# A new order inside each slot of a software-pipelined attention stage: three small copies ahead of the last exponential, the output projection ahead of the transposes, queries in two buffers

## The chip, the core and the metric

The kernel runs on one core of a Trainium2 chip. Its time is the device time of one execution in microseconds. The engines are TensorE (PE in the profile, its weight loads PEld), VectorE (DVE), ScalarE (ACT), GpSimd (POOL) and SyncE (SP), each with an instruction stream of its own, executed in the order in which it is written. They meet only at semaphores.

## The reference, cut to what matters

64 blocks of 128 tokens, 256 channels, 16 heads of width 16: cross attention inside each block, with float32 accuracy, then a routed feed-forward layer with 8 experts, two of which serve each token.

```python
def xattn(x_q, x_kv, ...):
    q, k, v = x_q @ W_q.T + b_q, x_kv @ W_k.T + b_k, x_kv @ W_v.T + b_v
    scores = einsum('bhqd,bhkd->bhqk', split(q), split(k)) / sqrt(16)
    ctx = einsum('bhqk,bhkd->bhqd', softmax(scores), split(v))
    return merge(ctx) @ W_out.T + b_out

def ffn(x, ...):
    logits = x @ Wr + br;  top2 = top_k(logits, 2);  gates = softmax(top2 values)
    a, g = split(x @ W1[e] + b1[e]);  out_e = (silu(a) * g) @ W2[e] + b2[e]
    return sum over the two experts of gate * out_e

x = x + xattn(layernorm(x), ctx_1024, ...)
x = x + ffn(layernorm(x), ...)
```

## The kernel before

The program has two parts with a barrier between them: `attention` (to about 609 us of the trace), which also computes the routing and scatters each token's row to its experts' regions, and `experts`. The change lies wholly in `attention`.

`attention` handles one block of 128 tokens per slot. `run` (line 190) calls a prologue `before()` and then `slot(t)` for t = 0 to 69 on every engine; each engine has its own slot function, written by hand, and that order is all the scheduling there is. The work is pipelined over slots. In slot t TensorE does, in this order:

- `scores(t)` (line 302): the scores with queries in the partitions, into banks 0 to 3, only for their row maxima
- transposes of the normalized rows of block t-4 (line 378) into bank 7
- one quarter of the query and key projections of the next group of four blocks (`qk_proj`, 512 columns wide, bank 5)
- the output projection of block t-3 (`split3` with `ctxT_hi`), again into bank 7, once ScalarE has copied the transposes out of it
- every fourth slot the ranks of the routing (lines 400, 401), then the router logits of block t-4 (line 410)
- `scores_T(t-1)` (lines 316, 321): the scores again, keys in the partitions, minus the maximum, into banks 0 to 3; it needs the maxima of block t taken out of them first
- `v_proj(t+4)` into bank 7, the small transpose of the maxima of block t (line 424)
- `pv(t-1, b)` (line 337) for the four chunks b of four heads; chunk b needs its exponential. Between chunks 1 and 2 stands `to_T(t+9)` (line 266), the transpose of the normalized input of a later block into bank 6

A product of float32 accuracy is made of three products of `hi` and `lo` parts (lines 257, 258, 259, a helper, so all such products have these lines). ScalarE makes the `hi` part, VectorE or GpSimd the `lo` part.

ScalarE in slot t: `rows` of block t-4 (the second layer norm, line 530); in odd slots `ln1_norm` (484); the copy `xn_T` of the transposes (538); `qk_out` (464 for queries, 467 for keys); in the first slot of a group one small exponential of the gates (544); the four exponentials `exps(t-1, b)` (492); the copy of the transposed maxima (552, a DMA then spreads them); `ctxT_hi` of block t-2 (558); `v_rows` (475); `xT_hi` (446); in even slots `ctx_hi` (452).

VectorE in slot t: `ctx_by_token` of block t-2 (725, needs the last PV product); the four row maxima (595); minus the maximum in two bf16 parts (733, 739); `xT_lo(t+8)` (590); x2 of block t-3 (751); the normalized context (755) and its transpose (766); the logits (769); statistics and routing pieces, and every second slot the statistics of a later input block. GpSimd computes reciprocal square roots (811 to 814), `ctxT_lo` (887), x plus bias (869), the scatters (835, each an indirect DMA) and in odd slots `ctx_lo` (824).

The queries of channel half 0 are kept in three buffers (`qT0`, by group modulo 3), those of half 1 in two. Slots are counted below by q = t modulo 4, the place in the group.

Of the kernel before, what the change touches and what calls it, by code (L numbers as in the profile page):

```python
# [5 lines left out]
F32 = mybir.dt.float32  # L6
# [8 lines left out]
P = 128  # L15
# [59 lines left out]
def attention(nc, sem, bank, consts, ident, ones_bf, cm, s_const, s_carry, NB, NI, REG, xs,  # L75
# [17 lines left out]
    with ExitStack() as ctx:  # L93
# [14 lines left out]
        zero = sb("zero", [P, H], F32)  # L108
# [12 lines left out]
        qT0 = sb("q_T0", [P, 3, GB * P], F32)  # L121
        qT1 = sb("q_T1", [P, 2, GB * P], F32)
# [127 lines left out]
        def _(pe):  # L250
# [41 lines left out]
            def scores(t):  # L292
                g, par, sl = t // GB, (t // GB) % 2, slice((t % GB) * P, (t % GB + 1) * P)
                q_T = (qT0[:, g % 3, sl], qT1[:, g % 2, sl])
# [4 lines left out]
                for c in range(KC):  # L299
                    for b in range(NCH):  # L300
                        rows = slice(32 * b, 32 * (b + 1))
                        last = mm(bank[b][:, c * 2 * P:(c + 1) * 2 * P].rearrange("p (e n) -> p e n", e=2),  # L302
                                  q_T[c][rows, :], kT[rows, par, c, :, sl], start=True, stop=True)
# [3 lines left out]
            def scores_T(t):  # L307
                g, par, sl = t // GB, (t // GB) % 2, slice((t % GB) * P, (t % GB + 1) * P)
                q_T = (qT0[:, g % 3, sl], qT1[:, g % 2, sl])
# [7 lines left out]
                for r in range(HC):  # L317
                    c, e = r // 2, r % 2
                    for b in range(NCH):
                        rows = slice(32 * b, 32 * (b + 1))  # L320
                        last = mm(bank[b][:, r * P:(r + 1) * P], kT[rows, par, c, e, sl], q_T[c][rows, :],  # L321
# [19 lines left out]
            def before():  # L341
# [23 lines left out]
                to_T(LB, bank[6])  # L365

            def slot(t):
                q, g = t % GB, t // GB + 1
                if real(t):
                    scores(t)  # L370
                if real(t - 4):

                    pe.wait_ge(s_n2, count(t - 4))
                    pe.wait_ge(s_v, min(t + 4, NB))
                    if real(t - 4):
                        pe.wait_ge(s_x2, count(t - 4))
                    for c in range(KC):
                        last = nc.tensor.transpose(bank[7][:, c * P:(c + 1) * P],
                                                   xr[:, (t - 4) % LB, c * P:(c + 1) * P], ident)
# [7 lines left out]
                if real(t - 3):  # L387

                    pe.wait_ge(s_cl, count(t - 3))
                    pe.wait_ge(s_v, min(t + 4, NB))  # L390
                    if real(t - 4):
                        pe.wait_ge(s_nT, count(t - 4))
                    split3(bank[7][:, 0:D], [ch[:, c, :] for c in range(KC)], [cl[:, c, :] for c in range(KC)],
                           [w_hi[:, 3, c, :] for c in range(KC)], [w_lo[:, 3, c, :] for c in range(KC)]
                           ).then_inc(s_out, 1)
# [33 lines left out]
                if real(t + 9):  # L429
                    pe.wait_ge(s_xl, t + 9)  # L430
# [944 lines left out]
```

## Time and profile before

| | |
|---|---|
| runs shown | 1317.07, 1317.83, 1321.74 us; median 1317.83 |
| the profiled execution | 1321.74 us, of which the span of instructions is 1319.8 us |
| attention part | about 0 to 609 us of the span |
| steady slots of it | 100 to 480 us, PE 92 to 93% busy, DVE 90 to 91%, ACT 67%, POOL 62 to 65% |
| expert part | 609 to 1319 us |

The profile counts an engine as busy while an instruction is shown on it. Instructions that follow one another directly overlap by about a tenth of a microsecond, so what a row costs its engine in a full queue is the distance from start to start and not the duration shown. The idle time before a row is credited to the engine that released the last of the semaphores it waited for; where that engine had been done long before, another was the real one.

### The profile page before, as it was taken

How to read it: one execution, taken by the hardware profiler on the slowest of the kernel's cores; microseconds unless marked ns; L12 is line 12 of the kernel's file. 1: busy time of each engine (PE TensorE's matmuls, PEld its weight loads, DVE VectorE, ACT ScalarE, POOL GpSimd, SP SyncE). 2: the span in 40 equal slices, each digit the busy share in tenths (PEclk: the TensorE clock that was granted, in tenths of full speed). 3: DMA queues.
4: the chain of work that ended last, by engine and by line, in shares of the span. 5: the costliest groups of instructions: out<-in, count | busy, mean ns of one | idle time of the engine just before them, and what ended most of it. 6: DMA issues, size and time to landing. Idle time of an engine off the chain costs nothing.

```text
span 1319.8 us, 38223 instructions
## 1 busy us (share of the span) xinstructions
PE 1177.9 (89%) x12680; PEld 1044.8 (79%) x12681; DVE 1032.4 (78%) x2933; ACT 757.1 (57%) x1497; POOL 625.0 (47%) x729
## 2 busy tenths in 40 slices
PE   4999999999999999840499999999999999999986
PEld 3677777677777777530499999999999999999886
DVE  4788999999999988844478888888788887887763
ACT  4676666666666666422365555555655556555542
POOL 5245666666666665553034444344343443432323
PEclk9999999999999999955699999999999999999998
DMA  4122333333332322216667776767767677675653
GB/s 162 36 75 84 98 99 96 97 100 101 100 94 92 97 72 74 76 63 204 213 177 165 183 163 178 183 161 182 170 171 187 163 180 172 166 188 145 157 137 36
DMA packets 106958, 174.78 MB, mean 132 GB/s; under 512 B 13600, under 2 KB 82400, under 8 KB 106848
## 3 DMA queue, kind: packets, MB, share of 16 engines
q1 hardware_dynamic: 77808, 134.45, 32.0%
q0 software_dynamic: 26592, 36.46, 16.6%
q10 hardware_dynamic: 2448, 2.44, 0.6%
q8 instruction: 65, 1.06, 0.3%
q14 instruction: 45, 0.37, 0.1%
HBM read 125.17 MB, written 47.60 MB: 131 GB/s over the span
## 4 chain that ended last, share of the span: by engine, by line
PE 41%; DMA 8%; issue 2%; POOL 1%; SPq 1%; DVE 0%; ACTq 0%; ACT 0%; POOLq 0%; DVEq 0%
PE bank L1065 8%; PE bank L1066 8%; PE bank L1067 8%; DMA out_rows<-y_gated,block_tokens 6%; PE bank L1080 4%; PE bank L1081 4%; PE bank L1082 4%; PE bank L1054 2%; DMA w_raw<-in_L_ffn_W 1%; PE bank L1083 1%; POOL out_rows L1313 1%; SPq L1014 0%; DMA routed_rows<-block_rows 0%; DVE act L1268 0%; ACTq L988 0%
## 5 line engine op out<-in xcount | busy, mean ns | idle before, releaser
L1313 POOL DMA_INDIRECT out_rows<-y_gated,block_tokens x142 | 267.1, 1881 | 438.0 <-DVE y_gated L1283 340.6
L1065 PE MATMUL bank<-block_T_hi,w_hi 128*128 128x256 f32 x1136 | 332.0, 292 | 11.7 <-DVE block_T_lo L1258 11.7
L1066 PE MATMUL bank<-block_T_lo,w_hi 128*128 128x256 f32 x1136 | 319.8, 282 | 0.0
L1067 PE MATMUL bank<-block_T_hi,w_lo 128*128 128x256 f32 x1136 | 319.6, 281 | 0.0
L1065 PEld LDWEIGHTS bank<-block_T_hi,w_hi 128*128 128x128 f32 x1136 | 217.2, 191 | 13.6 <-DVE block_T_lo L1258 9.6
L1066 PEld LDWEIGHTS bank<-block_T_lo,w_hi 128*128 128x128 f32 x1136 | 216.9, 191 | 0.0
L1067 PEld LDWEIGHTS bank<-block_T_hi,w_lo 128*128 128x128 f32 x1136 | 216.1, 190 | 0.0
L1151 ACT ACTIVATE act_hi<-act 128x512 fp32r<-128x512 f32 x142 | 89.8, 632 | 196.1 <-DVE act L1268 196.1
L492 ACT ACTIVATE probs_T<-bank 128x512 f32<-128x512 f32 x256 | 132.1, 603 | 97.5 <-PE bank L321 97.5
L1268 DVE SCALAR_TENSOR_TENSOR act<-bank,block_b,silu_a 128x256 f32<-128x256 f32 x284 | 124.3, 479 | 68.2 <-PE bank L1067 60.8
L1241 DVE TENSOR_TENSOR w_lo<-w_raw,w_hi 128x1024 fp32r<-128x1024 f32 x142 | 167.9, 1223 | 11.8 <-ACT w_hi L1128 11.4
L595 DVE TENSOR_REDUCE row_max<-bank 128x4 f32<-128x512 f32 x256 | 158.6, 681 | 20.0 <-PE bank L302 20.0
L1143 ACT ACTIVATE silu_a<-bank,block_b 128x256 f32<-128x256 f32 x284 | 119.2, 471 | 84.7 <-PE bank L1067 82.7
L1080 PE MATMUL bank<-w_hi,act_hi 128*128 x568 | 165.7, 292 | 0.0
L1081 PE MATMUL bank<-w_lo,act_hi 128*128 x568 | 159.8, 281 | 0.0
L1082 PE MATMUL bank<-w_hi,act_lo 128*128 x568 | 159.7, 281 | 0.0
L1128 ACT ACTIVATE w_hi<-w_raw 128x1024 fp32r<-128x1024 f32 x142 | 141.4, 1043 | 11.0 <-DMA w_raw<-in_L_ffn_W 11.0
L835 POOL DMA_INDIRECT routed_rows<-rows,dest_i x128 | 127.6, 997 | 39.1 <-issue 30.0
L1080 PEld LDWEIGHTS bank<-w_hi,act_hi 128*128 128x128 f32 x568 | 107.9, 190 | 0.1
L1274 DVE TENSOR_TENSOR act_lo<-act,act_hi 128x512 fp32r<-128x512 f32 x142 | 98.3, 693 | 12.0 <-ACT act_hi L1151 2.9
L1082 PEld LDWEIGHTS bank<-w_hi,act_lo 128*128 128x128 f32 x568 | 107.3, 189 | 0.0
L1081 PEld LDWEIGHTS bank<-w_lo,act_hi 128*128 128x128 f32 x568 | 107.3, 189 | 0.0
(159 smaller groups left out, 2501.0 us busy)
## 6 DMA issues: line engine op xcount, KB each, us to landing
w_raw<-in_L_ffn_W SPq DMA_DIRECT2D x71, 1024.0 KB, 6.3
block_rows<-routed_rows SPq DMA_DIRECT2D x71, 272.0 KB, 3.3
x_in<-in_x SPq DMA_DIRECT2D x64, 128.0 KB, 2.3
ctx_T<-in_ctx SPq DMA_DIRECT2D x16, 512.0 KB, 3.6
x_res<-in_x SPq DMA_DIRECT2D x64, 128.0 KB, 2.7
out_rows<-x SPq DMA_DIRECT2D x64, 128.0 KB, 2.2
w_raw<-in_L_ffn_W SPq DMA_DIRECT2D x8, 512.0 KB, 7.7
out_rows<-y_gated,block_tokens POOLq DMA_INDIRECT x142, 4.3
```

The costliest lines, as they stand in the source:

```text
L492: nc.scalar.activation(pT[:, b, :], bank[b][:, :], ACT.Exp, scale=SCALE).then_inc(s_exp, 1)
L595: V.tensor_reduce(mx[:, t % 2, HC * b:HC * (b + 1)], bank[b][:, :].rearrange("p (h k) -> p h k", h=HC), AX_X, ALU.max).then_inc(s_mx, 1)
L835: G.indirect_dma_start(out=xs[:, :], out_offset=bass.IndirectOffsetOnAxis(ap=dsti[:, (t // GB) % 2, t % GB, k:k + 1], axis=0), in_=xr[:, t ...
L1065: mm(dst, w1h[:, k, c, at:at + P], xh[:, k, c, :], start=(c == 0), stop=False)
L1066: mm(dst, w1h[:, k, c, at:at + P], xl[:, k, c, :], start=False, stop=False)
L1067: last = mm(dst, w1l[:, k, c, at:at + P], xh[:, k, c, :], start=False, stop=(c == KC - 1))
L1080: mm(dst, h, w2h[:, bass.ds(at, D)], start=(c == 0), stop=False)
L1081: mm(dst, h, w2l[:, bass.ds(at, D)], start=False, stop=False)
L1082: mm(dst, l, w2h[:, bass.ds(at, D)], start=False, stop=False)
L1128: nc.scalar.activation(w1h[:, u % 2, c, :], w1r[:, u % 2, c, :], ACT.Copy).then_inc(s_w1h, 1)
L1241: V.tensor_tensor(w1l[:, u % 2, c, :], w1r[:, u % 2, c, :], w1h[:, u % 2, c, :].bitcast(F32), ALU.subtract).then_inc(s_w1l, 1)
L1313: nc.gpsimd.indirect_dma_start(out=out[:, :], out_offset=bass.IndirectOffsetOnAxis(ap=tk[:, u % U, t:t + 1], axis=0), in_=yg[:, u % 2, t, ...
```

## The change

Five edits, all in the slots.

1. TensorE: the output projection of block t-3 moves up, to stand right after `scores(t)`; the transposes of block t-4 come behind it and go to bank 6 instead of bank 7. Bank 6 is shared with `to_T`, so both wait until the other's contents have been taken out.
2. `to_T`, `xT_hi` and `xT_lo` work on block t+8 in slot t. Before it was t+9 for the first two and t+8 for the last. So `xT_lo` now follows in the same slot; it moves from behind the maxima to the end of VectorE's slot. The prologue no longer transposes block 8.
3. ScalarE: `v_rows`, the copy of the maxima and `ctxT_hi` move from behind the fourth exponential to places before the third and the fourth.
4. The queries are kept in two buffers per half. The copy of the first query half of a group (q = 0) now waits until `scores_T` of the same slot is done, where before that of a group earlier was enough.
5. `minus_max` high part: one-source `tensor_scalar` instead of `scalar_tensor_tensor` with a tile of zeros.

```diff
-        qT0 = sb("q_T0", [P, 3, GB * P], F32)
-        qT1 = sb("q_T1", [P, 2, GB * P], F32)
+        qT = sb("q_T", [P, 2, KC, GB * P], F32)
...
             def slot(t):
                 q, g = t % GB, t // GB + 1
                 if real(t):
                     scores(t)
+                if real(t - 3):
+
+                    pe.wait_ge(s_cl, count(t - 3))
+                    pe.wait_ge(s_v, min(t + 4, NB))
+                    split3(bank[7][:, 0:D], [ch[:, c, :] for c in range(KC)], [cl[:, c, :] for c in range(KC)],
+                           [w_hi[:, 3, c, :] for c in range(KC)], [w_lo[:, 3, c, :] for c in range(KC)]
+                           ).then_inc(s_out, 1)
                 if real(t - 4):
 
                     pe.wait_ge(s_n2, count(t - 4))
-                    pe.wait_ge(s_v, min(t + 4, NB))
-                    if real(t - 4):
-                        pe.wait_ge(s_x2, count(t - 4))
+                    pe.wait_ge(s_xl, min(t + 8, NB))
+                    if real(t - 5):
+                        pe.wait_ge(s_nT, count(t - 5))
                     for c in range(KC):
-                        last = nc.tensor.transpose(bank[7][:, c * P:(c + 1) * P],
+                        last = nc.tensor.transpose(bank[6][:, c * P:(c + 1) * P],
...
-                if real(t - 3):
-
-                    pe.wait_ge(s_cl, count(t - 3))
-                    pe.wait_ge(s_v, min(t + 4, NB))
-                    if real(t - 4):
-                        pe.wait_ge(s_nT, count(t - 4))
-                    split3(bank[7][:, 0:D], [ch[:, c, :] for c in range(KC)], [cl[:, c, :] for c in range(KC)],
...
-                if real(t + 9):
-                    pe.wait_ge(s_xl, t + 9)
-                    to_T(t + 9, bank[6])
+                if real(t + 8):
+                    if real(t - 4):
+                        pe.wait_ge(s_nT, count(t - 4))
+                    pe.wait_ge(s_xl, t + 8)
+                    to_T(t + 8, bank[6])
...
                 act.wait_ge(s_qk, GB * g + o + 1)
-                if o == 0 and g >= 3:
-                    act.wait_ge(s_st, GB * (g - 2) * NCH)
-                if o > 0 and g >= 2:
+                if o == 0 and g >= 2:
                     act.wait_ge(s_st, GB * (g - 1) * NCH)
...
                 if real(t - 1):
-                    for b in range(NCH):
-                        exps(t - 1, b)
+                    exps(t - 1, 0)
+                    exps(t - 1, 1)
+                if real(t + 4):
+                    v_rows(t + 4, bank[7])
                 if real(t):
                     act.wait_ge(s_mt, count(t))
...
+                if real(t - 1):
+                    exps(t - 1, 2)
                 if real(t - 2):
                     act.wait_ge(s_cT, count(t - 2))
...
                     nc.scalar.activation(ch[:], cT[:], ACT.Copy).then_inc(s_ch, 1)
-                if real(t + 4):
-                    v_rows(t + 4, bank[7])
-                if real(t + 9):
-                    xT_hi(t + 9, bank[6])
+                if real(t - 1):
+                    exps(t - 1, 3)
+                if real(t + 8):
+                    xT_hi(t + 8, bank[6])
...
-                    V.scalar_tensor_tensor(nm[:, 0, :], mx[:, t % 2, :], -1.0, zero[:], ALU.mult, ALU.add).then_inc(s_nmh, 1)
+                    V.tensor_scalar(nm[:, 0, :], mx[:, t % 2, :], -1.0, None, ALU.mult).then_inc(s_nmh, 1)
...
-                if real(t + 8):
-                    xT_lo(t + 8, bank[6])
                 u = t - 3
...
                 if q == 0 and real(t - 8):
                     carry(t - 8, 3)
+                if real(t + 8):
+                    xT_lo(t + 8, bank[6])
```

How the instructions stand on the engines. ScalarE, a slot with q = 0, from the copy of the transposes on, before (probs_T are the exponentials, minus_max_T the maxima, ctxT_hi the context's high part, v_ones the values, t_hi the input's high part):

```order
L538 ACTIVATE xn_T<-bank 128x256 [waits logits_done,xn2_T_done]
L464 ACTIVATE q_T<-bank,consts 128x512 [waits scoresT_done,qk_proj_done]
L544 ACTIVATE gate_exp<-gate_diff 128x4 [waits gate_diff_done]
L492 ACTIVATE probs_T<-bank 128x512 [waits pv_done,scoresT_done] x4
L552 ACTIVATE minus_max_T<-bank 32x128 [waits max_rows_loaded0,max_T_done]
L558 ACTIVATE ctxT_hi<-ctx_norm_T 128x256 [waits out_proj_done,ctx_norm_T_done]
L475 ACTIVATE v_ones<-bank 128x16x16 [waits pv_done,v_proj_done]
L446 ACTIVATE t_hi<-bank 128x2x128 [waits xT_done]
```

The same stretch in the changed program:

```order
L528 ACTIVATE xn_T<-bank 128x256 [waits logits_done,xn2_T_done]
L455 ACTIVATE q_T<-bank,consts 128x512 [waits scoresT_done,qk_proj_done]
L534 ACTIVATE gate_exp<-gate_diff 128x4 [waits gate_diff_done]
L483 ACTIVATE probs_T<-bank 128x512 [waits pv_done,scoresT_done] x2
L466 ACTIVATE v_ones<-bank 128x16x16 [waits pv_done,v_proj_done]
L544 ACTIVATE minus_max_T<-bank 32x128 [waits max_rows_loaded0,max_T_done]
L483 ACTIVATE probs_T<-bank 128x512 [waits pv_done,scoresT_done]
L552 ACTIVATE ctxT_hi<-ctx_norm_T 128x256 [waits out_proj_done,ctx_norm_T_done]
L483 ACTIVATE probs_T<-bank 128x512 [waits pv_done,scoresT_done]
L440 ACTIVATE t_hi<-bank 128x2x128 [waits xT_done]
```

Three copies have moved in between the exponentials, in every slot. The query copy keeps its place and the names of its waits, but the count of `scoresT_done` that it asks for is four blocks higher.

TensorE at the start of a slot, before:

```order
L302 MATMUL bank<-k_T_by_parity,q_T 128x256 x8
L378 MATMUL bank<-consts,rows 128x128 x2
L257 MATMUL bank<-t_hi,w_hi 128x512
L258 MATMUL bank<-t_lo,w_hi 128x512
L259 MATMUL bank<-t_hi,w_lo 128x512
L257 MATMUL bank<-t_hi,w_hi 128x512
L258 MATMUL bank<-t_lo,w_hi 128x512
L259 MATMUL bank<-t_hi,w_lo 128x512
L257 MATMUL bank<-w_hi,ctxT_hi 128x256
```

and in the changed program:

```order
L300 MATMUL bank<-k_T_by_parity,q_T 128x256 x8
L256 MATMUL bank<-w_hi,ctxT_hi 128x256
L257 MATMUL bank<-w_lo,ctxT_hi 128x256
L258 MATMUL bank<-w_hi,ctxT_lo 128x256
L256 MATMUL bank<-w_hi,ctxT_hi 128x256
L257 MATMUL bank<-w_lo,ctxT_hi 128x256
L258 MATMUL bank<-w_hi,ctxT_lo 128x256
L381 MATMUL bank<-consts,rows 128x128 x2
L256 MATMUL bank<-t_hi,w_hi 128x512
```

The six products of the output projection (ctxT_hi, ctxT_lo) have moved ahead of the transposes (rows) and the query and key projection (512 columns).

VectorE around the maxima, before:

```order
L725 STREAM_TRANSPOSE ctx_by_token<-bank 128x512
L595 TENSOR_REDUCE row_max<-bank 128x4 x4
L733 SCALAR_TENSOR_TENSOR minus_max<-row_max,zero 128x16
L736 RECIPROCAL recip_sum<-ctx_by_token 128x16
L739 SCALAR_TENSOR_TENSOR minus_max<-row_max,minus_max 128x16
L590 TENSOR_TENSOR t_lo<-bank,t_hi 128x2x128
L751 TENSOR_TENSOR x<-bank,x_res_bo 128x256
```

and in the changed program, from the last instruction of the slot before:

```order
L584 TENSOR_TENSOR t_lo<-bank,t_hi 128x2x128
L719 STREAM_TRANSPOSE ctx_by_token<-bank 128x512
L589 TENSOR_REDUCE row_max<-bank 128x4 x4
L727 TENSOR_SCALAR minus_max<-row_max 128x16
L730 RECIPROCAL recip_sum<-ctx_by_token 128x16
L733 SCALAR_TENSOR_TENSOR minus_max<-row_max,minus_max 128x16
L743 TENSOR_TENSOR x<-bank,x_res_bo 128x256
```

The low part of the input (t_lo) has moved from behind the maxima to a place before the context's transpose of the next slot, and the first of the two minus_max steps has one source.

## Rows read from the trace of the kernel before

**Rows 1.** Busy time of each engine in a steady stretch, with granted clock and DMA.

```profile
200.00:300.00 100.00, 92.39 (x1291) 70.72 (x1287) 90.61 (x328) 67.56 (x157) 65.22 (x107) 1.00 0.30 96
```

**Rows 2.** Waits of PE, 60 to 500 us: us in total, times, longest.

```profile
PE bank L337 <- ACT probs_T L492: 12.0, 21, 0.6
PE bank L378 <- ACT rows L530: 11.7, 26, 0.5
PE bank L257 <- ACT xn_T L538: 4.9, 12, 0.4
```

**Rows 3.** Timeline of PE, one slot with q = 0: start, us, operation.

```profile
330.12 1.15 PE L302 MATMUL bank<-k_T_by_parity,q_T 32*128 32x256 f32 x16
...
334.01 0.40 PE L316 MATMUL bank<-minus_max_rows,ones_bf 2*128 2x512 bf16 x4
...
335.23 0.39 PE L257 MATMUL bank<-w_hi,t_hi 128*128 128x256 f32 x1
...
337.19 0.68 PE L337 MATMUL bank<-probs_T,v_ones 128*32 128x128 f32 x16
337.80 0.50 PE L302 MATMUL bank<-k_T_by_parity,q_T 32*128 32x256 f32 x4
```

**Rows 4.** Timeline of PE, the starts of the slots with q = 1 and 2.

```profile
303.68 1.15 PE L302 MATMUL bank<-k_T_by_parity,q_T 32*128 32x256 f32 x16
...
313.31 1.15 PE L302 MATMUL bank<-k_T_by_parity,q_T 32*128 32x256 f32 x16
```

**Rows 5.** Timeline of ACT in the slot of rows 3.

```profile
333.06 0.69 ACT L464 ACTIVATE q_T<-bank,consts 128x512 f32<-128x512 f32 x1 [1.00 <-PE bank L259]
...
335.33 2.06 ACT L492 ACTIVATE probs_T<-bank 128x512 f32<-128x512 f32 x4 [1.49 <-PE bank L321]
337.25 0.26 ACT L552 ACTIVATE minus_max_T<-bank 32x128 bf16<-32x128 bf16 x1
337.41 0.40 ACT L558 ACTIVATE ctxT_hi<-ctx_norm_T 128x256 fp32r<-128x256 f32 x1
337.71 0.36 ACT L475 ACTIVATE v_ones<-bank 128x256 f32<-128x256 f32 x1
337.98 0.36 ACT L446 ACTIVATE t_hi<-bank 128x256 fp32r<-128x256 f32 x1
```

**Rows 6.** Timeline of DVE and POOL in a slot with q = 1.

```profile
308.84 1.96 DVE L755 TENSOR_TENSOR ctx_norm<-ctx_by_token,recip_sum 128x128 f32<-128x128 f32 x2
...
309.16 1.28 POOL L824 TENSOR_TENSOR t_lo<-ctx_T,t_hi 128x512 fp32r<-128x512 f32 x1
...
311.46 0.17 DVE L651 TENSOR_TENSOR rank_base<-bank,consts 128x32 f32<-128x32 f32 x1
```

**Rows 7.** Timeline of PE, end of the prologue and slots 0 and 1.

```profile
27.24 1.10 PE L358 MATMUL bank<-w_in,ctx_by_token 128*128 128x256 f32 x4 [0.75 <-ACT v_ones L475]
30.86 0.41 PE L266 MATMUL bank<-consts,xn 128*128 128x128 f32 x2 [2.52 <-ACT xn L484]
...
36.66 1.15 PE L302 MATMUL bank<-k_T_by_parity,q_T 32*128 32x256 f32 x16
...
40.45 0.40 PE L316 MATMUL bank<-minus_max_rows,ones_bf 2*128 2x512 bf16 x4 [1.05 <-DVE row_max L595]
...
44.23 1.15 PE L302 MATMUL bank<-k_T_by_parity,q_T 32*128 32x256 f32 x16
```

**Rows 8.** Timeline of PE and POOL, slot 63 and the last slots.

```profile
553.70 1.15 PE L302 MATMUL bank<-k_T_by_parity,q_T 32*128 32x256 f32 x16
...
577.97 0.55 PE L257 MATMUL bank<-w_hi,ctxT_hi 128*128 128x256 f32 x1 [0.56 <-ACT xn_T L538]
...
584.48 1.03 POOL L835 DMA_INDIRECT routed_rows<-rows,dest_i  x1 [1.30 <-DMA routed_rows<-rows,dest_i]
```

**Rows 9.** Timeline of POOL and DVE, last routing step.

```profile
590.31 0.96 POOL L835 DMA_INDIRECT routed_rows<-rows,dest_i  x1 [0.30 <-issue]
...
590.62 0.16 DVE L677 TENSOR_SCALAR token_f<-token_f 128x4 f32<-128x4 f32 x1
```

More of the change, by code:

```diff
@@ L107, in attention @@
         mhalf = sb("minus_half", [P, 2], F32)
-        zero = sb("zero", [P, H], F32)
+        zero = sb("zero", [P, 2], F32)
         x_in = sb("x_in", [P, LB, D], F32)
@@ L292, in scores @@
             def scores(t):
-                g, par, sl = t // GB, (t // GB) % 2, slice((t % GB) * P, (t % GB + 1) * P)
-                q_T = (qT0[:, g % 3, sl], qT1[:, g % 2, sl])
+                par, sl = (t // GB) % 2, slice((t % GB) * P, (t % GB + 1) * P)
                 if t % GB == 0:
@@ L302, in scores @@
                         last = mm(bank[b][:, c * 2 * P:(c + 1) * 2 * P].rearrange("p (e n) -> p e n", e=2),
-                                  q_T[c][rows, :], kT[rows, par, c, :, sl], start=True, stop=True)
+                                  qT[rows, par, c, sl], kT[rows, par, c, :, sl], start=True, stop=True)
                         if c == KC - 1:
@@ L307, in scores_T @@
             def scores_T(t):
-                g, par, sl = t // GB, (t // GB) % 2, slice((t % GB) * P, (t % GB + 1) * P)
-                q_T = (qT0[:, g % 3, sl], qT1[:, g % 2, sl])
+                par, sl = (t // GB) % 2, slice((t % GB) * P, (t % GB + 1) * P)
                 pe.wait_ge(s_mrow[t % 2], pairs(t, 32))
@@ L320, in scores_T @@
                         rows = slice(32 * b, 32 * (b + 1))
-                        last = mm(bank[b][:, r * P:(r + 1) * P], kT[rows, par, c, e, sl], q_T[c][rows, :],
+                        last = mm(bank[b][:, r * P:(r + 1) * P], kT[rows, par, c, e, sl], qT[rows, par, c, sl],
                                   start=False, stop=(r == HC - 1))
@@ L364, in before @@
                 pe.wait_ge(s_xl, LB)
-                to_T(LB, bank[6])
             def slot(t):
@@ L386, in slot @@
                     qk_proj(g, q, bank[5])
-                if real(t - 3):
-                    pe.wait_ge(s_cl, count(t - 3))
-                    pe.wait_ge(s_v, min(t + 4, NB))
-                    if real(t - 4):
-                        pe.wait_ge(s_nT, count(t - 4))
-                    split3(bank[7][:, 0:D], [ch[:, c, :] for c in range(KC)], [cl[:, c, :] for c in range(KC)],
-                           [w_hi[:, 3, c, :] for c in range(KC)], [w_lo[:, 3, c, :] for c in range(KC)]
-                           ).then_inc(s_out, 1)
                 if q == 1 and real(t - 9):
@@ L519, in before @@
                 ln1_norm(LB)
-                xT_hi(LB, bank[6])
                 act.wait_ge(s_chi, 2 * KC)
```

7 lines of the change are left out of this document (2 added, 5 removed).

## The prediction, made before the changed kernel was run

> **What bounds the kernel now.** The change lies in the attention part, so I read only that part's stages. The table by stretches comes first: in a steady 100 us PE is busy 92.4 and DVE 90.6 us at full granted clock [rows 1], so both are nearly full and a slot (one block) can only win what PE idles. The list of waits says how much that is: three kinds, on the last stage's exponentials, on `rows`, on `xn_T`, 28.6 us together in some 52 slots [rows 2]. The timeline then shows that they fall unevenly. A slot with q = 0 runs from 330.12 to 337.80, 7.68 us, and PE has no gap in it [rows 3]; one with q = 1 takes 9.63 (303.68 to 313.31) [rows 4]; the whole group of four takes 337.80 - 303.68 = 34.12, so the two others share 16.81. I write X for the start of `scores` in a slot and V for the start of `v_proj`. In rows 3, X to V is 335.23 - 330.12 = 5.11, V to the next X is 2.57. So the longer slots hold some 1.5 to 1.9 us of waiting each, and short ones none.
>
> **The change, first half of the slot (X to V).** The output projection no longer stands behind the copy `xn_T`, and the transposes no longer right behind the scores, where `rows` was late. Both waits (16.6 us in all [rows 2]) should go, since `rows` gets 0.7 us more and `xn_T` has the whole query and key projection to be done in. No product is added: every slot then needs the 5.11 of rows 3 (5.17 with the rank products). Next bound in line: `scores_T` needs the maxima. In slot 1, where PE waits for them, they allow it 40.45 - 36.66 = 3.79 after X [rows 7]; the order of work brings PE there at 334.01 - 330.12 = 3.89 [rows 3]. Cover 0.10.
>
> **Second half (V to the next X).** Here the three copies count. The exponentials start 0.10 after V (335.33 against 335.23 [rows 3, 5]). From start to start an exponential costs (2.06 - 0.60)/3 = 0.486, with 0.60 the duration of one (the whole of four is 2.06), a copy behind an exponential starts 337.25 - 335.33 - 3 x 0.486 = 0.46 after it; the maxima's copy costs 0.16, `ctxT_hi` 0.30, `v_rows` 0.27 [rows 5]. In the new order the fourth exponential starts at V + 0.10 + 0.486 + 0.46 + 0.27 + 0.16 + 0.46 + 0.30 = V + 2.24 and ends at V + 2.84. Before, it ended at V + 0.10 + 2.06 = V + 2.16, just ahead of the last PV chunk, so nothing showed. Now that chunk waits. It takes 0.30 (two take 337.80 - 337.19 = 0.61 [rows 3]), and the hand-over I take as 0.12, between nothing and 0.2: the next X is at V + 3.26, not 2.57. The slot becomes 5.11 + 3.26 = 8.37. That is 0.69 more where PE had no gap, and about 0.1 to 1.3 less where it had.
>
> For the long slots the waits on VectorE must be out of the way too. In q = 1 PV waited for `rank_base`, ending 311.63, because `ctx_norm` took 1.96 us beside GpSimd's `ctx_lo` [rows 6]. With `xT_lo` gone from between, VectorE reaches `ctx_norm` about 0.33 earlier in its slot, but GpSimd's step keeps its place behind ScalarE's `ctxT_hi` and two scatters, so I expect the collision to stay. `rank_base` would end 0.2 to 0.3 later on the clock than the fourth exponential likes: 0.1 more, 8.52 for q = 1 with the ranks. In q = 3 it ends in time.
>
> The query buffers: at q = 0 the copy must now wait for `scores_T`, so it stands before the exponentials at the worst moment. Its start-to-start cost is its 0.69 less the overlap of 0.1 = 0.58 [rows 5]; the small gate exponential goes with it (about 0.1), 0.03 for waiting on the last chunk instead of the first. So q = 0 takes 8.37 + 0.71 = 9.08. Before, it was hidden in a wait of 1 us on ScalarE.
>
> The group: 9.08 + 8.52 + 2 x 8.37 = 34.34, against 34.12. The waits removed are paid back by those added.
>
> `xT_lo` at the end of the slot waits for `xT_hi`, that is for ScalarE's last step, V + 3.07, 0.19 before the next X. It ends at X + 0.37, `ctx_by_token` (0.70) lets the maxima start at X + 1.0; the scores let them start at X + 1.17. Covered by 0.17. The `tensor_scalar` costs what the step before it cost, or 0.03 less, on VectorE only: nothing.
>
> **Sum over the 62 slots from 1 to 62.** Before: 553.70 - 36.66 = 517.04 [rows 7, 8]. After: slot 1 (bound by the maxima to V, 3.79 + 1.22 = 5.01, no `ctxT_hi` yet, so 2.96 behind it) 7.97; slots 2 and 3 5.01 + 3.26 = 8.27 each; 14 groups of 34.34 = 480.8; slots 60 to 62, with no values and no input to copy, 7.57 as slot 1 was (44.23 - 36.66 [rows 7]) plus the copies left, 0.16 + 0.30: 8.03 each, 24.1. Together 529.4: **+12.4**. Slots 63 and 64 +0.6.
>
> **Start.** PE sat 2.52 us before transposing block 8 [rows 7], and this is gone from the prologue. Slot 0 can start at 28.34, when line 358 ends, and is bound by the maxima (maxima's small transpose at X + 4.1, 0.5 behind it), so slot 1 starts at about 33.0, not 36.66: **-3.6**. Nothing gained would be the other bound.
>
> **End.** The last blocks drain through a chain with PE almost idle: output projection, x2, second norm, rows, scatter. The last projection started at 577.97, behind transposes of the block before and its copy [rows 8]; in the new order it goes ahead. I reckon 1.2 us earlier for block 62 and 2.5 for block 63, and GpSimd's last scatters, which run one behind the other from 584.48, 2.6 to 4.4 earlier. I take **-3.5**, with 0 and -4.8 as ends.
>
> Sum: 12.4 + 0.6 - 3.6 - 3.5 = +5.9. The profiled execution took 1321.74, 1.9 more than its span, so it would be 1327.6; it was the slowest of the three, and on the median of 1317.83 I predict **1324 us**. The expert part keeps its time.
>
> **Rivals.** *(a) The chain over three engines slips.* Slower by more: fourth exponential, `xT_hi`, `xT_lo`, `ctx_by_token`, maxima, `scores_T`. Its covers are 0.17 and 0.10, 0.27 in all. If each of four hand-overs costs 0.1 more than I gave, 0.13 to 0.17 is left over in some 60 slots: +10, **1334**. For it: VectorE is 90% full. Against: in a group's first slot there is more room.
>
> *(b) The copies hide between the exponentials.* Faster: if the three cost only half of their 0.73, a slot is 8.0 and a group 34.34 - 4 x 0.37 = 32.9, 14 groups save 21, and the result is +5.9 - 22 = -16, **1302**. It breaks even at 0.09 less per slot (5.9 / 63), and is faster by over half a per cent from 0.2 less. Against it: every pair of neighbours in rows 5 keeps the same overlap of 0.1, whatever the kinds.
>
> *(c) The steady slots come out even or the ends win more*: waits and copies cancel fully, and the sum is within 3 us of nothing, **1318**.
>
> *(d) The one-source step stalls beside scatters.* VectorE's `tensor_scalar` falls among GpSimd's scatters in two slots of four; a pair of scatters takes 0.96 + 0.30 + 0.96 = 2.2 [rows 9], and a step that falls into its first half and waited for its end would be some 1.35 late, x2 with it, and `v_proj`, which needs x2 0.7 before it is held up, would slip 0.7 twice in a group: 13 x 1.4 = +18, **1342**. In the trace a `tensor_scalar` of 128x4 that ran inside a scatter took its usual 0.16 [rows 9]. The Trainium skill (SBUF — State Buffer, Who interferes with whom) says that `tensor_scalar` can enter a mode that takes both ports, and that it and GpSimd then block each other for a whole instruction. By that rule case (d) is what happens; rows 9 do not agree with it, for an operand of another size.
>
> The same section says that the order of issue decides who blocks, and that a VectorE instruction with two SBUF inputs contends with a GpSimd one that reads SBUF. The 1.96 us of rows 6 agree. By it, if `ctx_norm` got ahead of `ctx_lo`, VectorE would have 1.5 us more in two slots of four; PV would still wait for the fourth exponential, and the sum stays.
>
> **How the numbers follow.** What a measurement of this kernel can tell from no change is about 0.5%, 6.6 us: 1311.2 to 1324.4. My forecast has 0.52, with a range of its own of 1318 to 1330 (0.1 us per slot either way is 6 us), and is split in half by the bound of 1324.4. (a) 0.18, (d) 0.07, (b) 0.11, (c) 0.12. So slower 0.26 + 0.18 + 0.07 = 0.51, faster 0.11, the same 0.38. The range leaves out (b) and (d): 1311 to 1336.
>
> **What would show it.** Right: the steady stretch has a period of 34.3 per group, with slots of 9.1, 8.5, 8.4, 8.4 instead of 7.7, 9.6, 7.7, 9.1; PE's waits are on the exponentials in nearly every slot and gone from `rows` and `xn_T`; slot 1 starts at about 33. Wrong: waits of `scores_T` on the maxima or of the transposes on `xT_lo` (a), slots of 8.0 (b), a `tensor_scalar` far above 0.2 us (d).

## The result, and the profile after

The change makes the kernel slower: 1358.31 us median (1355.37 to 1360.23, 4 runs) against 1319.19 (4 runs beside it), ratio 1.0293, 95% interval 1.0266 to 1.0322. The prediction of 1324 us has the sign right and misses the size by 34 us; the time lies outside its range. Rather more than half of the loss, 21.4 of 39 us, comes from a collision between two engines that the forecast took to stay as it was; without it the change would still be slower.

The steady stretch of the table after the change, to hold against [rows 1] (in the changed kernel, `L256` to `L258` are the products of hi and lo parts, `L300` the scores, `L334` PV, `L589` the maxima, `L727` the negation, `L743` x2, `L747` `ctx_norm`, `L818` `ctx_lo`, `L829` the scatter):

```profile
200.00:300.00 100.00, 90.08 (x1231) 67.03 (x1227) 86.53 (x309) 62.71 (x145) 58.80 (x98) 1.00 0.28 93
```

The waits of PE from 60 to 500 us, against [rows 2]:

```profile
PE bank L256 <- DVE x L743: 17.5, 20, 1.0
PE bank L334 <- ACT probs_T L483: 16.6, 55, 0.4
PE bank L334 <- DVE rank_base L645: 1.8, 9, 0.2
```

And the starts of a slot with q = 0, the one after it and the next, in the timeline of PE, against [rows 3, 4]:

```profile
346.60 0.71 PE L300 MATMUL bank<-k_T_by_parity,q_T 32*128 32x256 f32 x8
...
355.87 0.50 PE L300 MATMUL bank<-k_T_by_parity,q_T 32*128 32x256 f32 x4
...
365.26 0.50 PE L300 MATMUL bank<-k_T_by_parity,q_T 32*128 32x256 f32 x4
```

The waits on `rows` and `xn_T` are gone, as forecast, and PV waits for the exponentials in nearly every slot, also as forecast. But a new wait leads the list: `v_proj` waits for x2, 20 times, up to 1.0 us. The slot with q = 0 takes 355.87 - 346.60 = 9.27 and the one with q = 1 takes 365.26 - 355.87 = 9.39. Read off in the same way, the steady group is 9.27, 9.40, 8.43, 9.40 = 36.5 us. The forecast was 9.08, 8.52, 8.37, 8.37 = 34.34. So two slots of four are 0.9 to 1.0 longer than forecast, the other two are close. (In the slot with q = 1 the wait on x2 is some 0.8, in the one with q = 3 0.96.)

Here is one such slot (q = 3, PE 337.20 to 346.60), all engines:

```profile
335.91 0.40 ACT L552 ACTIVATE ctxT_hi<-ctx_norm_T 128x256 fp32r<-128x256 f32 x1
...
337.20 1.15 PE L300 MATMUL bank<-k_T_by_parity,q_T 32*128 32x256 f32 x16
...
340.38 0.97 POOL L829 DMA_INDIRECT routed_rows<-rows,dest_i  x1 [0.30 <-issue]
...
340.88 1.82 DVE L727 TENSOR_SCALAR minus_max<-row_max 128x16 bf16<-128x16 f32 x1
...
341.37 1.29 POOL L818 TENSOR_TENSOR t_lo<-ctx_T,t_hi 128x512 fp32r<-128x512 f32 x1
...
342.91 0.43 DVE L743 TENSOR_TENSOR x<-bank,x_res_bo 128x256 f32<-128x256 f32 x1
343.25 0.48 DVE L747 TENSOR_TENSOR ctx_norm<-ctx_by_token,recip_sum 128x128 f32<-128x128 f32 x2
...
343.39 0.39 PE L256 MATMUL bank<-w_hi,t_hi 128*128 128x256 f32 x1 [0.96 <-DVE x L743]
```

The first step of the negated maxima takes 1.82 us instead of 0.17 and ends within 0.05 of GpSimd's `ctx_lo` (342.70 against 342.66). x2 stands two small steps behind it, and `v_proj` behind x2: 0.96 us of PE idle. `ctx_norm`, which in the kernel before took 1.96 beside `ctx_lo` [rows 6], now takes its free 0.48. The stall has not grown. It has moved from a step behind x2 to a step ahead of it. The groups of both steps over 60 to 560 us say the same (busy us, mean ns), first before, then after:

```profile
L755 DVE TENSOR_TENSOR ctx_norm<-ctx_by_token,recip_sum 128x128 f32<-128x128 f32 x120 | 61.9, 556 | 0.0
L733 DVE SCALAR_TENSOR_TENSOR minus_max<-row_max,zero 128x16 bf16<-128x16 f32 x60 | 12.0, 199 | 2.1
```

```profile
L727 DVE TENSOR_SCALAR minus_max<-row_max 128x16 bf16<-128x16 f32 x56 | 44.1, 788 | 1.9
L747 DVE TENSOR_TENSOR ctx_norm<-ctx_by_token,recip_sum 128x128 f32<-128x128 f32 x112 | 27.1, 282 | 0.0
```

**Why it moved.** Measured from the start of the slot's `scores`, with the kernel before in the slot of [rows 4, 6], which has q = 1: there `ctx_lo` stood at 309.16 - 303.68 = 5.48. In the change it stands at 341.37 - 337.20 = 4.17, in both odd slots. It comes 1.31 earlier. Its step hangs on GpSimd's `ctxT_lo`, and that on ScalarE's `ctxT_hi` of the slot before, now 1.29 ahead of the next `scores` (335.91). These lines of the kernel before show 0.40 (303.28), and the negation 4.12 after `scores` (307.80), 1.36 ahead of `ctx_lo`:

```profile
303.28 0.40 ACT L558 ACTIVATE ctxT_hi<-ctx_norm_T 128x256 fp32r<-128x256 f32 x1
...
307.80 0.17 DVE L733 SCALAR_TENSOR_TENSOR minus_max<-row_max,zero 128x16 bf16<-128x16 f32 x1
```

In the change the negation stands at 3.68 (340.88), 0.49 ahead of `ctx_lo`. The third edit put `ctxT_hi` ahead of an exponential and made the slot end later; both bring GpSimd's work ahead against the next slot's start, by 1.29 - 0.40 = 0.89 of the 1.31. The rest is a wait of 0.35 of GpSimd on VectorE's input statistics in the slot with q = 1, which is gone. In the slots with q = 3 the kernel before had `ctx_lo` at 326.08 - 321.00 = 5.08 and the negation at 324.68 - 321.00 = 3.68: there GpSimd's side alone moved, by 0.91.

The kernel before shows the same collision once, in slot 55: the two-source step took 1.63 us with `ctx_lo` 0.29 behind it.

```profile
495.30 1.63 DVE L733 SCALAR_TENSOR_TENSOR minus_max<-row_max,zero 128x16 bf16<-128x16 f32 x1
...
495.59 1.29 POOL L824 TENSOR_TENSOR t_lo<-ctx_T,t_hi 128x512 fp32r<-128x512 f32 x1
```

### The profile page after: what moved, and what is told of

Its sections match the earlier page's. It is cut to its first block, busy times and chain, and to the rows that moved or that the text cites. A ratio compares the mean times of both kernels' runs of the same rounds, so it can differ in the third digit from the quotient of the medians.

```text
span 1355.5 us, 38180 instructions
## 1 busy us (share of the span) xinstructions
PE 1200.4 (89%) x12680; PEld 1051.9 (78%) x12681; DVE 1040.6 (77%) x2933; ACT 760.7 (56%) x1497; POOL 624.3 (46%) x729
## 4 chain that ended last, share of the span: by engine, by line
PE 40%; DMA 7%; issue 2%; POOL 1%; SPq 1%; DVE 0%; ACTq 0%; ACT 0%; POOLq 0%; DVEq 0%
PE bank L1059 8%; PE bank L1060 8%; PE bank L1061 8%; DMA out_rows<-y_gated,block_tokens 5%; PE bank L1074 4%; PE bank L1075 4%; PE bank L1076 4%; PE bank L1048 2%; DMA w_raw<-in_L_ffn_W 1%; PE bank L1077 1%; POOL out_rows L1307 1%; SPq L1008 0%; DMA routed_rows<-block_rows 0%; ACTq L982 0%; DVE act L1262 0%
## 5 line engine op out<-in xcount | busy, mean ns | idle before, releaser
L589 DVE TENSOR_REDUCE row_max<-bank 128x4 f32<-128x512 f32 x256 | 158.9, 682 | 18.1 <-PE bank L300 18.1
L483 ACT ACTIVATE probs_T<-bank 128x512 f32<-128x512 f32 x256 | 142.6, 584 | 32.9 <-PE bank L318 29.9
L829 POOL DMA_INDIRECT routed_rows<-rows,dest_i x128 | 127.6, 997 | 39.1 <-issue 30.0
L334 PE MATMUL bank<-probs_T,v_ones 128*32 128x128 f32 x2048 | 104.4, 291 | 33.7 <-ACT probs_T L483 25.0
L805 POOL TENSOR_TENSOR ln_minus_mean<-zero,ln_mean_var 128x1 f32<-128x1 f32 (+1 forms) x96 | 19.9, 207 | 191.0 <-DVE ln_var_eps L774 176.0
```

The lines of the kernel that those rows point to most:

```text
L483: nc.scalar.activation(pT[:, b, :], bank[b][:, :], ACT.Exp, scale=SCALE).then_inc(s_exp, 1)
L589: V.tensor_reduce(mx[:, t % 2, HC * b:HC * (b + 1)], bank[b][:, :].rearrange("p (h k) -> p h k", h=HC), AX_X, ALU.max).then_inc(s_mx, 1)
L829: G.indirect_dma_start(out=xs[:, :], out_offset=bass.IndirectOffsetOnAxis(ap=dsti[:, (t // GB) % 2, t % GB, k:k + 1], axis=0), in_=xr[:, t ...
```

## The experiments

All times are medians, ratios are against the kernel before, run in the same sequence on the same chip. Over the sequences the median of the kernel before lies between 1319.2 and 1321.4 us, so a difference between times of two sequences is uncertain by some 2 us.

**Form or place.** The first run undoes edit 5 alone.

```diff
-V.tensor_scalar(nm[:, 0, :], mx[:, t % 2, :], -1.0, None, ALU.mult)
+V.scalar_tensor_tensor(nm[:, 0, :], mx[:, t % 2, :], -1.0, zero[:], ALU.mult, ALU.add)
```

> The changed kernel with one edit undone: the high part of minus the maximum is made by scalar_tensor_tensor with a tile of zeros again. Theory P (place): the 1.82 us of that step in every second slot come from where it now stands, half a us ahead of GpSimd's ctx_lo, and any form that reads two SBUF tensors (this one, or the low part behind it) is held up the same; the stall stays ahead of x2, the group of four slots keeps 36.5 us, and the time stays within 3 us of 1358. Theory F (form): only the one-source form takes both ports and is held up; then both steps pass in under 0.2 us, the collision falls on the normalized context behind x2, the group takes 34.5 and the time is 1358 - 14 x 2 = 1330, or 1326 as first predicted.

Measured: 1356.46 us, ratio 1.0263 (1.0244 to 1.0281). The slots keep 9.26, 9.41, 8.41, 9.40, and the two-source step takes as long at the same place:

```profile
176.34 0.97 POOL L829 DMA_INDIRECT routed_rows<-rows,dest_i  x1 [0.30 <-issue]
...
176.83 1.82 DVE L727 SCALAR_TENSOR_TENSOR minus_max<-row_max,zero 128x16 bf16<-128x16 f32 x1
...
177.32 1.28 POOL L818 TENSOR_TENSOR t_lo<-ctx_T,t_hi 128x512 fp32r<-128x512 f32 x1
```

For the hold beside `ctx_lo` the form doesn't matter. The mirror image, edit 5 alone in the kernel before:

> The kernel before with one edit alone: the high part of minus the maximum by one-source tensor_scalar. There this step stands 1.4 us ahead of ctx_lo, inside a scatter. Theory P: it passes in under 0.4 us and the time stays within 3 us of 1319. Theory F (as the rival in the prediction had it): it is held up by the scatters and ctx_lo until these end, 2.7 us, in two slots of four, x2 and v_proj behind it: +10 to +25 us.

Measured: 1321.6 us over 10 runs, ratio 1.0004 (0.9991 to 1.0016). Edit 5 is worth nothing, as the prediction said. But this pair shows that the form does matter beside a scatter. In slot 56 the step starts 0.58 into a scatter in both kernels. With two sources it takes its usual 0.18; with one source 0.37, up to the scatter's end (first before, then this run):

```profile
503.19 0.97 POOL L835 DMA_INDIRECT routed_rows<-rows,dest_i  x1 [0.30 <-issue]
503.77 0.18 DVE L733 SCALAR_TENSOR_TENSOR minus_max<-row_max,zero 128x16 bf16<-128x16 f32 x1
```

```profile
503.71 0.97 POOL L835 DMA_INDIRECT routed_rows<-rows,dest_i  x1 [0.30 <-issue]
504.29 0.37 DVE L733 TENSOR_SCALAR minus_max<-row_max 128x16 bf16<-128x16 f32 x1
```

Started 0.68 or 0.69 in, with no `ctx_lo` behind, the one-source step took 0.26 (5 times here) and the two-source step 0.17 or 0.18 (in the kernel before and with a late `ctx_lo`). It is a second, smaller hold, and it costs PE nothing here.

**Take the collision away.** In two runs `ctx_lo` goes to the end of GpSimd's slot, in the change and in the kernel before.

```diff
-                if q % 2 == 1 and real(GB * (g + 1)):
-                    ctx_lo(g + 1, q // 2)
...
                     G.tensor_tensor(cl[:], cT[:], ch[:].bitcast(F32), ALU.subtract).then_inc(s_cl, 1)
+                if q % 2 == 1 and real(GB * (g + 1)):
+                    ctx_lo(g + 1, q // 2)
```

> The changed kernel, and GpSimd's ctx_lo moved from behind the scatters to the end of its slot, behind ctxT_lo; the same work. Theory P: no VectorE step with two SBUF inputs meets ctx_lo any more; no step of minus_max above 0.4 us, slots of 9.2, 8.5, 8.4, 8.4, group 34.5 instead of 36.5: 14 x 2 = 28 less, 1330. If scatters alone hold up the one-source form as long (theory F), a stall of up to 1 us shows at minus_max in some slots, with less gain, 1340 to 1350. If neither is the cause, 1358.

> The kernel before, and only GpSimd's ctx_lo moved to the end of its slot. If the collision with ctx_norm (1.96 us in two slots of four) is what makes the slots with q = 1 and 3 long, they fall from 9.63 and 9.12 to about 8.8 and 8.4: 1.5 per group, 14 groups, -21 us, 1298. If the waits on rows and xn_T bound these slots anyway, under 5 us.

Measured: 1336.88 us, 1.0124 (1.0104 to 1.0144), for the change; 1304.98, 0.9879 (0.9857 to 0.9902), for the kernel before. Both are some 7 us above what was expected, and the mechanism holds: the expectations counted the gain in 14 groups, but the collision fills both odd slots in only 10 of them (groups 3 to 12), in both kernels. From slot 4 to slot 60 the gain is 505.96 - 485.62 = 20.3 instead of 28, and 15.0 instead of 21. In the change the slots become 9.26, 8.58, 8.43, 8.43 = 34.70, and the wait on x2 has left the list. That group is the prediction's 34.34 but for 0.36. In the kernel before the group goes from 34.12 to 7.68 + 8.99 + 7.69 + 8.44 = 32.80: its collision had not been harmless either. The collision costs the change 21.4 us and the kernel before some 16.

This run also separates `ctx_lo` from the scatter beside it. The scatters still stand there, and all 46 negations (one-source) that ran inside one took 0.17 or 0.18, about half of them at the very offset (0.50 after its start) at which the step took 1.82 with `ctx_lo` behind:

```profile
312.30 0.96 POOL L829 DMA_INDIRECT routed_rows<-rows,dest_i  x1 [0.30 <-issue]
...
312.80 0.17 DVE L727 TENSOR_SCALAR minus_max<-row_max 128x16 bf16<-128x16 f32 x1
```

**The other side, and in between.** Two more places for `ctx_lo` in the change: ahead of both scatters, beside the maxima, which read PSUM; and between the two scatters.

> The changed kernel with ctx_lo moved to the other side of its collision: ahead of the two scatters instead of behind them, so that it runs beside VectorE's maxima, which read PSUM. Theory (only VectorE steps with an operand in SBUF are held; the maxima are not): the maxima keep 2.48 us for four, the negation 0.17 although scatters now start later, slots as in the kernel with late ctx_lo (9.26, 8.58, 8.43, 8.43), 1337 us. Rival (any VectorE step beside ctx_lo is held up): the maxima take about 1.3 longer in q = 1 and q = 3 and the transposed scores wait for them, 1365 us or more.

> The changed kernel with ctx_lo between the two scatters instead of behind them, so that it starts about 1.2 us earlier and has run for some 0.7 us when the negation of the maxima comes. It asks how long the hold is. Theory (the step is held until ctx_lo ends, no longer): tensor_scalar of 0.7 to 0.8 us in q = 1 and q = 3 instead of 1.82, x2 late by 0.6 at most, which PE's room ahead of x2 nearly hides, slots of 9.3, 8.6, 8.4, 8.5 and 1338 to 1341 us. Rival (a collision costs its 1.65 us wherever the step meets ctx_lo): 1.8 us again, slots of 9.4, 1358 us. Rival (a step that comes after ctx_lo has begun gets through at once): 0.17 us, 1337 us.

Measured: 1338.63 us (1.0135, 1.0096 to 1.0175) and 1334.14 (1.0117, 1.0082 to 1.0152). With `ctx_lo` first, it lay wholly inside 24 sets of four maxima, and these took 2.48 or 2.49 us each, as without it (the row here has three of the four). The negation now meets a scatter alone, 0.58 after its start:

```profile
310.44 1.89 DVE L589 TENSOR_REDUCE row_max<-bank 128x4 f32<-128x512 f32 x3 [0.23 <-PE bank L300]
...
310.91 1.29 POOL L818 TENSOR_TENSOR t_lo<-ctx_T,t_hi 128x512 fp32r<-128x512 f32 x1
...
312.37 1.04 POOL L829 DMA_INDIRECT routed_rows<-rows,dest_i  x1 [0.17 <-issue]
...
312.95 0.43 DVE L727 TENSOR_SCALAR minus_max<-row_max 128x16 bf16<-128x16 f32 x1
```

It is held to that scatter's end (312.95 + 0.43 = 313.38; 312.37 + 1.04 = 313.41), so a scatter alone holds the one-source step, but in its last half microsecond only. With `ctx_lo` in between, the negation comes 0.76 into it:

```profile
311.95 1.30 POOL L818 TENSOR_TENSOR t_lo<-ctx_T,t_hi 128x512 fp32r<-128x512 f32 x1
...
312.71 0.57 DVE L727 TENSOR_SCALAR minus_max<-row_max 128x16 bf16<-128x16 f32 x1
```

Held to the end of `ctx_lo` again (313.28 and 313.25) and no longer; at 0.57 the step takes a third of the 1.82, and slots of 8.56 and 8.42 show none of it, since PE's room ahead of x2 covers it. The expectation had 0.7 to 0.8 because it added the step's own 0.17 to what was left of `ctx_lo`; the held step ends with it. The rivals of a fixed price and of no price fall.

**The query buffers** (edit 4 undone, nothing else; three buffers for the first half again, with its old waits).

```diff
-qT = sb("q_T", [P, 2, KC, GB * P], F32)
+qT0 = sb("q_T0", [P, 3, GB * P], F32)
+qT1 = sb("q_T1", [P, 2, GB * P], F32)
```

> The changed kernel with three buffers again for the query half that is copied at q = 0 (edit on the query buffers undone, nothing else). Theory (the copy that waits for the transposed scores ahead of the exponentials is what makes the q = 0 slot 0.84 us longer than the q = 2 slot): q = 0 goes from 9.27 to 8.43, the other slots keep 9.40, 8.43, 9.40, 14 groups save 11.8 us: 1346 us. Rival (the copy's own time on ScalarE counts, not its wait): q = 0 stays at 9.2 or more, 1357 us.

Measured: 1347.5 us, 1.0191 (1.0143 to 1.0238). q = 0 goes from 9.27 to 8.42, the rest stays. Edit 4 costs 10.8 us.

**ScalarE's order** (edit 3 undone), with `ctx_lo` at the slot's end so that the collision doesn't cover it; then the same with three query buffers; then the exponentials together and `ctx_lo` where the change has it.

```diff
-                if real(t - 1):
-                    exps(t - 1, 0)
-                    exps(t - 1, 1)
-                if real(t + 4):
-                    v_rows(t + 4, bank[7])
+                if real(t - 1):
+                    for b in range(NCH):
+                        exps(t - 1, b)
...
+                if real(t + 4):
+                    v_rows(t + 4, bank[7])
                 if real(t + 8):
                     xT_hi(t + 8, bank[6])
```

> The changed kernel with GpSimd's ctx_lo at the end of its slot (1336.9 us) and, besides, the four exponentials of ScalarE together again, followed by mT, ctxT_hi, v_rows, xT_hi (edit on ScalarE's order undone). Theory S (the three copies ahead of the last exponential are all that holds PV): from the start of v_proj to the next scores 2.57 instead of 3.26, slots q = 2 and q = 3 of 7.74, group of 32.0 instead of 34.7, 1295 us. Rival L (the last step of VectorE, xT_lo, becomes the bound, since xT_hi is now ScalarE's last copy and ends some 0.4 us later against the next scores): maxima start 0.3 to 0.4 late in each slot, slots of 8.1, group of 33.3, 1314 us, and scores_T waits for the maxima.

> As the kernel with late ctx_lo and the exponentials together, and three query buffers besides: of the change only the order on PE, the bank of the transposes, x of eight blocks ahead and the place of xT_lo are left. Theory S: 12 us less than that kernel, 1283 us, with q = 0 as long as q = 2. Rival L: also 12 us less, from 1314 to 1302. Rival Q (with the exponentials together the query copy hides in ScalarE's slack): no difference between the two kernels.

> The changed kernel with the four exponentials together again and ctx_lo at its usual place. It asks whether the collision comes back to the first step of the negated maxima. Theory (place alone decides, and the place follows from the distance between ctxT_hi of the slot before and the next scores): ctxT_hi ends 0.1 to 0.2 later than in the change and the next slot starts 0.7 earlier, so the negation stands some 1.3 us ahead of ctx_lo as in the kernel before and is not hit; ctx_norm is, and costs PE little: 0 to 18 us above the kernel with late ctx_lo, and the tensor_scalar of 0.17 us everywhere. Rival (once xT_lo has left its place the negation is hit whatever the distance): tensor_scalar of 1.8 us at q = 1 and q = 3, 20 to 28 us above that kernel.

Measured: 1303.3 us (0.9854, 0.9807 to 0.9902), 1294.26 (0.9796, 0.9753 to 0.9838) and 1329.15 (1.0061, 1.0038 to 1.0083).

The first lies between the two theories: slots of 7.91 (q = 0: 8.77), where S said 7.74 and L 8.1. Against the run with late `ctx_lo`, 1336.9, edit 3 costs 33.6 us, 0.52 per slot. The second is 9 us faster and not 12, and q = 0 is as long as q = 2 (7.91); but the slot with q = 1 grew from 7.91 to 8.21, which takes back part of the gain.

The third is the check on the place. The negation is free again, and `ctx_norm` is hit as in the kernel before (compare 556 and 199 above):

```profile
L743 DVE TENSOR_TENSOR ctx_norm<-ctx_by_token,recip_sum 128x128 f32<-128x128 f32 x118 | 61.7, 563 | 0.0
L723 DVE TENSOR_SCALAR minus_max<-row_max 128x16 bf16<-128x16 f32 x59 | 12.0, 203 | 2.0
```

`ctx_lo` stands 1.05 behind the negation, against 0.49 in the change. So the theory of the place holds, and its price was wrong. It allowed 18 us above the first run, and it is 25.9, which is inside the rival's 20 to 28; what rules the rival out is the free negation. A late `ctx_norm` is paid for by PV, in q = 1 and q = 3 (9.23 and 9.12 against 7.9):

```profile
PE bank L334 <- ACT probs_T L483: 15.8, 24, 1.1
PE bank L334 <- DVE rank_base L641: 13.8, 11, 1.5
```

**What is left.** On top of the run of 1294.26: `xT_hi` ahead of `v_rows`; then also `ctx_lo` ahead of the scatters. (Both also put back a wait ahead of `v_proj` that only the first blocks meet.)

```diff
-                if real(t + 4):
-                    v_rows(t + 4, bank[7])
                 if real(t + 8):
                     xT_hi(t + 8, bank[6])
+                if real(t + 4):
+                    v_rows(t + 4, bank[7])
```

> The kernel with late ctx_lo, the exponentials together and three query buffers (1294.3 us, slots 8.21 and three times 7.91), with ScalarE's last two copies of the slot swapped: xT_hi now ahead of v_rows. Theory L (what makes its slots 7.91 and not the 7.74 of PE's own work is the chain xT_hi, xT_lo, ctx_by_token, maxima): xT_hi ends 0.23 earlier, slots of 7.74, some 55 slots save 0.17 each, 1285 us. Rival (PE's own work is already the bound, the 0.17 is its products): the slots stay at 7.91, 1294 us. Rival (the output projection, which waits for v_rows, gets late): slots above 7.91.

> The kernel with xT_hi ahead of v_rows, with ctx_lo ahead of the scatters instead of at the slot's end. If beside the maxima ctx_lo costs nothing and at the slot's end it had delayed the second norm's small steps or ctxT_lo, this is the fastest: 1280 to 1285 us. If place does not matter as long as ctx_lo is away from the negation and ctx_norm: the same time as that kernel within 3 us.

Measured: 1285.89 us (0.9722, 0.9685 to 0.9759) and 1288.64 (0.9747, 0.971 to 0.9783). The slots are 7.75 three times and 8.15 with the ranks, so the 0.17 was the chain `xT_hi`, `xT_lo`, `ctx_by_token`, maxima, as theory L has it. The place of `ctx_lo` makes no difference as long as it meets neither the negation nor `ctx_norm`. The first of the two is the fastest kernel of this study, 2.8% below the kernel before and 5.3% below the change. PE in its steady stretch:

```profile
200.00:300.00 100.00, 99.40 (x1430) 76.68 (x1432) 88.49 (x359) 73.26 (x170) 69.25 (x115) 1.00 0.33 106
```

## Why the prediction missed, point by point

**First half of the slot, 5.11.** Right. The waits on `rows` and `xn_T` are gone, and PE shows none on the maxima; V (the start of `v_proj`) is reached in time wherever x2 is.

**Second half, 3.26.** Right for the change: the slots with q = 2 take 8.43 against 8.37, and PV waits for the exponentials 55 times. The price of edit 3 on its own is 0.52 per slot and not 0.69, because with the exponentials together `xT_hi` comes later and its chain takes 0.17 of it; with `xT_hi` ahead of `v_rows` the whole 0.69 is there (8.43 against 7.75).

**Query buffers, 9.08 for q = 0.** Nearly: 9.27, 0.19 more than the sum gave.

**q = 1 and q = 3: the step that failed.** It was "GpSimd's step keeps its place behind ScalarE's `ctxT_hi` and two scatters, so I expect the collision to stay", and "In q = 3 it ends in time". `ctx_lo` does keep its place behind `ctxT_hi`; but `ctxT_hi` had itself been moved 0.9 towards the slot's start by edit 3, and the working followed only VectorE's side (0.33 earlier). Both sides had to be placed against the same start of `scores`. Then `ctx_lo` comes 0.49 behind the negation, where it hits a step ahead of x2. That is 9.40 instead of 8.52 and 8.37, 0.88 + 1.03 = 1.9 per group, and with 0.25 from the other two slots the 2.2 of 36.5 - 34.34.

**Rival (d)** was nearest, and the sign of being wrong that showed was its own, a `tensor_scalar` far above 0.2 us. The step held, the slack of 0.7 ahead of `v_proj` (held 1.65, paid 0.96 in q = 3) and the twice per group are as it said. Its reason, the one-source form beside a scatter, is real but small: such a step is held to the scatter's end (0.37 instead of 0.18), and at the offset of the change, 0.50, the scatter alone holds nothing. The 1.82 us come from `ctx_lo` and hit either form. The argument against it, [rows 9], was read from a step 0.31 into a scatter with nothing behind it on GpSimd. It was true of that place and said nothing about `ctx_lo`, nor about the scatter's second half. The Trainium skill (SBUF — State Buffer, Who interferes with whom) lets a `tensor_scalar` contend in its two-port mode and a step with two SBUF inputs contend with a GpSimd operation that reads SBUF; the trace agrees beside `ctx_lo`, where both forms were held for 1.8 us. The order of the recorded starts did not tell who is held: the negation started 0.49 ahead of `ctx_lo`, `ctx_norm` in [rows 6] 0.32 ahead, and both waited.

**The sum.** From the start of slot 4 to that of slot 60 the change takes 563.50 - 57.54 = 505.96, forecast 480.8: +25.2. (That is less than 14 groups of 2.2, as the full collision falls in groups 3 to 12 only.) Slots 60 to 62 take 25.74, forecast 24.1: +1.6, and these run partly at the lower clock (below). Slots 1 to 3 take 24.46, forecast 24.51. **Start**: slot 1 begins at 33.08, -3.6 as forecast. **End**: the second step that failed. From the start of slot 63 to the expert part it was 609.12 - 553.70 = 55.42 and is 647.22 - 589.24 = 57.98, +2.6 where the forecast had 0.6 - 3.5 = -2.9. The expert part took 2.4 less, which nothing in the change explains. The run with `ctx_lo` late tells what these misses come to without the collision: slots 4 to 59 take 485.62, still 4.8 over the forecast, slots 60 to 62 take 27.65, and the time of 1336.9 lies 13 us over the forecast, just past its outer range of 1311 to 1336. Slots 1 to 62 together are +39.1 instead of +12.4, and -3.6 + 39.1 + 2.6 - 2.4 = 35.7, which is what the spans differ by (1355.5 - 1319.8).

The end gains nothing from an earlier output projection. The last scatters follow one another on GpSimd from its own last `ctxT_lo` and not from the last projection. That projection now starts 0.78 behind this step instead of 1.99 (614.90 and 577.97), and in both kernels the expert part starts 33.1 us after the step all the same:

```profile
575.98 0.72 POOL L887 TENSOR_TENSOR ctxT_lo<-ctx_norm_T,ctxT_hi 128x256 fp32r<-128x256 f32 x1
...
609.12 0.95 POOL L1304 MEMSET bias_parts<- 128x1024 uint32 x1 [3.23 <-POOLq L93]
```

```profile
614.12 0.72 POOL L881 TENSOR_TENSOR ctxT_lo<-ctx_norm_T,ctxT_hi 128x256 fp32r<-128x256 f32 x1
...
647.21 0.95 POOL L1298 MEMSET bias_parts<- 128x1024 uint32 x1 [3.20 <-POOLq L93]
```

And that step comes 2.6 later after the start of slot 63 (24.88 against 22.28). What shows in its stretch is the lower clock: the sixteen score products of slot 63 took 2.09 us, against 1.15 in [rows 8]. The table by stretches has the granted clock as the third number from the right, first before, then after:

```profile
552.00:556.00 4.00, 3.27 (x52) 1.71 (x52) 1.89 (x4) 2.58 (x7) 2.95 (x6) 1.00 0.14 37
```

```profile
572.00:576.00 4.00, 3.13 (x50) 2.61 (x47) 3.65 (x10) 0.38 (x1) 2.09 (x3) 1.00 0.19 70
...
588.00:592.00 4.00, 3.88 (x35) 2.25 (x36) 1.37 (x3) 1.09 (x3) 3.33 (x4) 0.50 0.16 55
```

From 572 to 576 us PE was busy 3.13 of 4 us at full clock (2.4 GHz); in the next 4 us the granted clock was 0.61, and slot 63 ran at 0.50, that is 1.2 GHz. In the kernel before slot 63 still began at full clock. Why it falls sooner here, no run separates: over the kernels tried, from the start of slot 63 to the expert part takes 52.9 to 58.0 us.

**What each edit is worth.** Edit 3, 33.6 us, or 29.2 with the collision left in (1358.31 - 1329.15). Edit 4, 10.8 or 9.0. The moved collision is in part edit 3's own doing, so the two don't add. Edits 1 and 2 gain: the run of 1294.26 differs from the kernel before with late `ctx_lo` (1304.98) by them and the form of edit 5, -10.7 us, 3 of it at the start. The prediction saw their gain paid back, and was right in that.

## What to carry to other kernels

When an engine's order is changed, place both partners of each known collision against one common mark, here the start of a slot, before saying that it stays where it was; the moved step may be the one on which the partner hangs. A stall is worth what stands behind the held instruction, so look for the next deadline there (x2), and don't trust that a stall in the present kernel is free: taking it out was worth 16 us by itself. A small operation without a deadline, like `ctx_lo`, is best put where the other engine works from PSUM or waits anyway.

## What the runs showed of the hardware

Beside GpSimd's `ctx_lo` (two sources in SBUF, 128x512, 1.28 us) three VectorE steps were held until it ended: the one-source `tensor_scalar` and the `scalar_tensor_tensor` (1.82 us each instead of 0.17) and the `tensor_tensor` of `ctx_norm` (1.76 instead of 0.28). The hold begins before the recorded start of `ctx_lo`: steps that started 0.3 to 0.5 ahead of it were held, one that started 0.73 ahead (slot 25 of the change) took 0.17. This was seen with `ctx_lo` right behind a scatter; how far ahead a hold begins elsewhere is open. The Trainium skill (Perfetto Trace Analysis, GPSIMD Engine Instruction) says that GpSimd's recorded spans are not to be trusted and that the spacing of starts is better; the trace agrees for the start, with this half microsecond, while the recorded end was within 0.05 us of the release.

Not every step is held. Maxima that read PSUM ran beside the same operation at their usual 2.48 us, 24 times. The Trainium skill (SBUF — State Buffer, Who interferes with whom) says that `tensor_reduce` never contends on this chip; the trace agrees. `xT_lo`, with one source in PSUM and one in SBUF, took its usual 0.42 beside a late `ctx_lo` (31 times), and the input statistics, which read SBUF, 0.41 beside GpSimd's `ctxT_lo` (12 times in the kernel before).

An indirect DMA issued by GpSimd holds VectorE's one-source step as well: 0.58 into its record and later, the step lasted up to the record's end (0.43 us, 0.37, 0.26 instead of 0.17), and at 0.50 it was free. The two-source step was free in the same places (0.17 or 0.18 at 0.58 to 0.77).
